# A max-pooling GNN layer: the gathered products pass through SBUF on ACT before DVE takes the maximum

### What does this kernel compute?

```python
p3 = _pool_max(x, edge_src, edge_dst)          # maximum over incoming edges, 0 for nodes without any
y3 = relu(concatenate([x, p3], axis=1) @ Wm3.T + bm3)
x = _layernorm(y3 + x, ln3_g, ln3_b)           # then the residual is added and a second layernorm follows
```

### What does the change do?

Where `empty` is given (the third fused layer alone), a new function `lift` on ACT copies each tile of a group's product from PSUM to one of two SBUF buffers with an Identity activation whose bias is the tile's column of `no_source`. DVE's `largest` then takes one maximum over all tiles of the chunk from that buffer, instead of one scalar_tensor_tensor per tile from PSUM. PE's wait for a free bank goes to the lift's semaphore. In ACT's loop `lift(c, g)` stands ahead of `layer(c - 1, g)`.

```diff
+    LIFTED = 2
...
+        if empty is not None:
+            lifted = k.sb("lifted", [P, LIFTED, 4, C])
+            s_lift = k.sem("lift")
...
+            def lift(c, g):
+
+                n = first_step(c, g)
+                t0, width = chunks[c]
+                act.wait_ge(s_mm, n + 1)
+                if n >= LIFTED:
+                    act.wait_ge(s_max, n - LIFTED + 1)
+                for j in range(width):
+                    last = act.activation(lifted[:, n % LIFTED, j, :], got[:, n % BANKS, j, :], ACT.Identity,
+                                          bias=empty[:, g, t0 + j:t0 + j + 1])
+                last.then_inc(s_lift, 1)
...
+                    if empty is not None:
+                        lift(c, g)
                     if c > 0:
                         layer(c - 1, g)
...
-                        pe.wait_ge(s_max, n - BANKS + 1)
+                        pe.wait_ge(s_max if empty is None else s_lift, n - BANKS + 1)
...
-                dve.wait_ge(s_mm, n + 1)
+                dve.wait_ge(s_mm if empty is None else s_lift, n + 1)
...
-                if empty is None:
-                    mine = acc[:, t0:t0 + width, :]
-                    dve.tensor_tensor(mine, got[:, n % BANKS, 0:width, :], mine, op).then_inc(s_max, 1)
-                else:
-                    for j in range(width):
-                        t = t0 + j
-                        last = dve.scalar_tensor_tensor(out=acc[:, t, :], in0=got[:, n % BANKS, j, :], scalar=empty[:, g, t:t + 1],
-                                                        in1=acc[:, t, :], op0=ALU.add, op1=op)
-                    last.then_inc(s_max, 1)
+                mine = acc[:, t0:t0 + width, :]
+                found = got[:, n % BANKS, 0:width, :] if empty is None else lifted[:, n % LIFTED, 0:width, :]
+                dve.tensor_tensor(mine, found, mine, op).then_inc(s_max, 1)
```

### Where does the old version spend its time?

The page is one execution under the profiler, slowest core; times in us unless marked ns, Lnnn a source line. Parts: engine busy times, 40 slices in busy tenths (PEclk is TensorE's granted clock), DMA queues, the critical chain, the costliest instruction groups (busy, mean ns, idle before and its releaser), DMA issues. The chain is left out here.

```text
span 3187.4 us, 49964 instructions
## 1 busy us (share of the span) xinstructions
PE 2016.4 (63%) x15604; PEld 1742.5 (55%) x15612; DVE 1730.5 (54%) x4691; ACT 815.7 (26%) x1596; POOL 1752.0 (55%) x1862
## 2 busy tenths in 40 slices
PE   2174000449985998588785899980369995087940
PEld 1163000338874887466674788870358885076930
DVE  6368493457665877588985155554245663000135
ACT  0031000158663000011111266660341112033420
POOL 0376776547775777466551767676367750600046
PEclk9586555779997999789996799995689995599975
DMA  0123000257767555464443211011156560344222
GB/s 9 49 78 37 7 1 18 75 168 222 203 192 183 168 162 157 111 190 140 124 128 97 56 10 11 10 11 10 53 172 178 174 158 1 116 140 138 91 79 80
DMA packets 297144, 319.19 MB, mean 100 GB/s; under 512 B 90644, under 2 KB 260168, under 8 KB 296930
## 3 DMA queue, kind: packets, MB, share of 16 engines
q1 hardware_dynamic: 217106, 174.03, 18.3%
q0 software_dynamic: 71040, 134.50, 16.5%
q10 hardware_dynamic: 8784, 8.00, 0.8%
HBM read 245.78 MB, written 70.56 MB: 99 GB/s over the span
## 5 line engine op out<-in xcount | busy, mean ns | idle before, releaser
L1572 PE MATMUL mix_got<-mix_parts,mix_onehot 128*128 128x256 bf16 x5625 | 677.4, 281 | 117.9 <-issue 31.0
L1369 POOL DMA_INDIRECT mix_rows<-table,residue x549 | 546.8, 996 | 253.1 <-DVE acc L1636 132.2
L1572 PEld LDWEIGHTS mix_got<-mix_parts,mix_onehot 128*128 128x128 bf16 x5625 | 563.0, 101 | 218.6 <-issue 75.0
L2208 POOL DMA_INDIRECT att_rows<-gat_table,att_slots x304 | 286.9, 944 | 119.3 <-issue 87.1
L192 POOL DMA_INDIRECT slot_table_f<-src_f,slot_i_f x256 | 276.9, 1082 | 115.3 <-issue 77.1
L1620 DVE TENSOR_TENSOR acc<-mix_got,acc 128x1024 f32<-128x1024 f32 (+1 forms) x210 | 232.6, 1108 | 82.5 <-PE mix_got L1572 68.0
L1636 DVE TENSOR_TENSOR acc<-acc,mix_rows 128x256 f32<-128x256 f32 x549 | 229.0, 422 | 77.2 <-DMA mix_rows<-table,residue 48.0
L1369 POOL DMA_INDIRECT sage_rows<-table,residue x183 | 185.8, 1015 | 71.5 <-issue 38.8
L1564 PE MATMUL sage_got<-sage_parts,sage_onehot 128*128 128x256 bf16 x1875 | 219.0, 276 | 3.1 <-DVE sage_parts L1602 2.6
L1564 PEld LDWEIGHTS sage_got<-sage_parts,sage_onehot 128*128 128x128 bf16 x1875 | 185.6, 99 | 31.9 <-DVE sage_parts L1602 2.9
L2860 DVE TENSOR_TENSOR e_y<-e_down,e_b 128x256 f32<-128x256 f32 x59 | 25.0, 424 | 322.6 <-PE e_down L2816 322.6
(11 more groups left out here) (539 smaller groups left out, 3622.5 us busy)
## 6 DMA issues: line engine op xcount, KB each, us to landing
mix_onehot<-kept SPq DMA_DIRECT2D x350, 128.0 KB, 2.7
kept<-mix_onehot SPq DMA_DIRECT2D x175, 128.0 KB, 3.7
sage_onehot<-kept SPq DMA_DIRECT2D x175, 128.0 KB, 2.7
e_w<-in_L_ffn_w_dram SPq DMA_DIRECT2D x32, 512.0 KB, 4.5
mix_source<-chosen SPq DMA_DIRECT2D x90, 128.0 KB, 4.2
sorted_x<-zeros SPq DMA_DIRECT2D x8, 1152.0 KB
mix_rows<-table,residue POOLq DMA_INDIRECT x549, 3.3
e_rows<-sorted_x ACTq DMA_DIRECT2D x61, 128.0 KB
```

What stands on the lines that cost most here:

```text
L1369: pool.indirect_dma_start(rows[:, i % RING, :], None, table[:, :], bass.IndirectOffsetOnAxis(ap=slots[:, at:at + 1], axis=0)).then_inc(s_r ...
L1572: last = nc.tensor.matmul(got[:, b, j, :], onehot[:, u % UNITS, j * P:(j + 1) * P], parts[:, part, t, :], start=(m == 0 and part == 0), st ...
L2208: pool.indirect_dma_start(rows[:, r, :], None, gat_table[:, :], bass.IndirectOffsetOnAxis(ap=slots[:, quarter, s:s + 1], axis=0)).then_inc ...
```

### How long did it take before?

| what | value |
|---|---|
| median of 3 runs | 3190.72 us (3186.76 to 3192.51) |
| profiled execution, own time | 3189.12 us |
| its span | 3187.4 us |
| PE busy | 2016.4 us (63%) |
| DVE busy | 1730.5 us (54%) |
| ACT busy | 815.7 us (26%) |
| POOL busy | 1752.0 us (55%) |
| maximum with bias, line 1624 | 375 instructions, 1363.1 to 1717.0 us |

### Faster or slower?

Slower: a run takes 0.80% more time than it did.

| | before | after |
|---|---|---|
| median | 3190.22 us (4 runs, 3186.76 to 3192.51) | 3215.19 us (4 runs, 3214.23 to 3217.71) |
| ratio to before | | 1.0080 (95% interval 1.0064 to 1.0096) |
| span of the profiled execution | 3187.4 us | 3213.8 us |
| DVE busy, whole span | 1730.5 us | 1690.9 us |
| ACT busy, whole span | 815.7 us | 955.6 us |

The kernel became 25 us slower. The third layer's first maximum starts at 1363.1 us before and 1364.7 us after, its last one at 1717.0 us before and 1744.0 us after, so the whole loss lies in this stage. The next two fences give the busy time over that stage, before and then after (columns as in the earlier trace rows).

The account below looks back on a forecast made before the run. The prediction took DVE to bound the third fused layer, PE close behind. Stalls of 71 us, less 40 us of DVE gain and 6 us of PE waits, made 25 us slower: 3215 us, range 3192 to 3236.

Parts of the forecast that it names:

- The mechanism: Third fused layer: ACT runs in program order, so DVE's next maximum needs a lift behind ACT's root (0.30 us) or normalisation (1.09 us).
- the stalls: Third fused layer: DVE idles about 2.0 us more per root, 2.8 us more per normalisation; about 71 us in all.
- the sum: Third fused layer: 71 us of stalls, less 40 us of DVE gain and 6 us of PE waits, gives 25 us slower.
- DVE's gain: Third fused layer: one four-tile maximum takes 1.22 us instead of 1.66 us, 0.44 us in 90 steps, 40 us in all.
- about 6 of the 11.5 us that DVE waited for PE: Idle time ahead of the third layer's maximum, released by PE: the stalls swallow perhaps 6 us of 11.5 us.
- ACT's added work: Third fused layer: 375 more activations, at most 165 us; ACT's sum stays far under the stage's 360 us.
- The rival: Third fused layer: stalls cost 1 us, the 40 us mostly stay, about 3180 us; faster by over 0.2% had chance 0.10.

### Why was the prediction right?

The prediction said 25 us slower, at 3215 us; measured were 25.0 us and 3215.19 us. The mechanism was right, and so was the direction. That the number was met so closely is partly luck: the stalls were put too high by about as much as two costs that the sum left out.

The main cause is the order of ACT's program. The lift of a group (ACT's copy of its product from PSUM to SBUF, which DVE's maximum reads) stands behind the previous group's square root or normalisation, which waits for DVE's statistics; so DVE, having delivered them, waits for root and lift, one after the other. The trace of the changed kernel shows 1.88 us of DVE idle behind each of 15 roots and 2.67 us behind each of 9 normalisations, where the kernel before had about 0.25 us; all such waits together, with the shorter ones of a last group and of the one-tile chunk, are 59.8 us. Two runs that changed only the order show it. With ACT's roots and normalisations put behind the next lift the kernel took 3188.24 us (ratio to before 0.9995, interval 0.9985 to 1.0005), all of the loss recovered. With ACT left alone and DVE folding its gathered rows after the normalisation work instead of ahead of it, it took 3193.86 us, 21 us recovered. The Trainium skill, "PSUM — Partial Sum Buffer", section "Engine vs sequencer instructions", states that ScalarE's queue is strictly first in, first out; the trace agrees, with a lift that started 0.20 us after its root and never ahead of one.

Point by point:

- DVE's gain was put at 40 us; its busy time in the stage fell by 37.2 us. Nearly right. A run with four separate maxima from SBUF gave back only 19 us of that, so about half comes from the plain maximum in place of the add-and-maximum with a scalar, and half from four tiles at once.
- The stalls were put at 71 us more than before; they came to about 52 us (59.8 us less some 33 waits of 0.25 us that were there already). Two sizes were too large: a lift of four took 1.55 to 1.6 us, not 1.75 us, and the root of a chunk's last group stalls DVE only 0.52 us, since four multiplications of 1.14 us together stand in between.
- The stalls were to swallow about 6 of the 11.5 us that DVE waited for PE. That came about: in the changed kernel only 4.9 us pass in which DVE waits and the product is not there yet, 6.6 us less.
- What the sum put at nothing is the lift's own time where the product comes late. DVE used to start on such a product at once; now it waits for the lift as well, up to 1.60 us for four tiles and 13.7 us over 17 waits. New waits for gathered rows add 6.5 us.
- ACT's added work was counted as free, since its sum stays far under the stage's 360 us. That step failed: with ACT doing as many activations of the same size and nobody reading them, the kernel took 3193.96 us, 6 us above the 3187.91 us of the kernel before, measured beside it. ACT's copies of transposed tiles feed PE, and PE waited 22.7 us for them instead of 14.2 us; that this is what the 6 us consist of is not shown.
- The rival, by which a stall costs only 1 us and most of the 40 us stay, did not occur: but for the last group's root, no such stall in a full chunk was under 1.88 us.

So in DVE's books 52 us of stalls, 13.7 us of lifts behind late products and 6.5 us of waits for rows, less 6.6 us of waits for PE and 37 us of work, make some 28 us, against the 27 us by which the stage grew. These are books and not what each term is worth by itself: curing the order brought back 27 us and not 52, and the 19 us of work that four separate maxima gave back to DVE moved the median by only 7.7 us, not clear of noise. No run measured what DVE's shorter maximum alone is worth.

My first cure for the order failed, and is instructive. With everything of a group, the copies for PE included, put behind the next lift, the kernel took 3248.19 us: DVE's wait behind the root fell to 0.25 us, but PE waited 61.4 us for copies. With the copies ahead of the next lift, and all else the same, it took the 3188.24 us above.

The best order only equals the kernel before, though DVE has about 38 us less to do (275.3 us busy from 1363 to 1720 us, against 313.45 us). In that run DVE waited 45.6 us for lifts, 31 us of it while a lift was being done on a product that had come late: the detour's own time, which no order removes where DVE is already waiting for PE. The lifts waited 88.7 us for PE's products, which speaks for PE as the next limit; no run took PE's waits away, so that stays open.

### What carries over to other kernels?

Before handing work to an idle engine, write down what stands ahead of it in that engine's program and what that waits for: if the helper must first wait for the very engine it is to help, every such place becomes a stall of that instruction plus the helper's work. Put the helper's work ahead of instructions that wait for the helped engine, but behind those that feed a third engine, or give the helped engine something independent to do meanwhile. Low busy time of the helper says nothing about either. Count the helper's own time, too, wherever the helped engine already waits for its input: there the detour comes on top.

### What did the runs show that was not expected?

The maximum over 128x1024 float32 took 1224 ns with the product in SBUF and 1221 ns with it in PSUM, and over 128x256 425 ns in both cases; the running maximum, the second operand and the result, lay in SBUF each time. Moving the one operand saved DVE nothing by itself. The Trainium skill, "VectorE: DVE Perf Modes", section "The TRN2 errata — SBUF-src ops pay a fixed extra latency per instruction", gives in its table a smaller fixed cost for SBUF sources (58 cycles against 120), and says itself that the SBUF figure comes out too short for single operations. In this trace's durations the difference doesn't show, and the measurement decides.

Back to back, the add-and-maximum with a scalar cost 1.66 us for four tiles of 128x256, and four plain maxima from SBUF 1.42 us; both are less than four times the single durations (476 and 420 ns), since successive instructions overlap in the trace.

TensorE's granted clock went back and forth between its two levels (1.2 and 2.4 GHz) in this stage; its mean was 0.87 of the upper one after and 0.90 before. PE's busy time for the same count of recorded matmuls (2103) rose from 277.2 to 288.2 us. With ACT's order cured the mean was 0.89 and PE's busy time 278.7 us (1363 to 1720 us), so most of this went with the order; what share of the 25 us the clock carries is not shown.
